# First attention: scores as 64x64 pieces, and the rotary exchange of halves by DMA in place of a projection

## The edit

Scores are made for two blocks at a time. Queries are stored densely; each matmul takes 64 rows (one head) and 64 columns (one block's queries), 16 matmuls of 128 columns a pair, into the four quarters of two banks: bank by head of the pair, half of the partitions by block. Every later step of an "s" then holds one head parity of two blocks. The projection with exchanged weights goes. VectorE multiplies the context keys by cosines and by signed sines, four DMAs of 32 partitions exchange the halves of the sine product, and GpSimd adds. The remaining projections and copies go by two head pairs (512 columns) at once, and all engines' orders in a slot change. The clearing of the query tiles goes, the fill of the DRAM buffer goes in 27 pieces in place of 14, and the experts' weights are loaded at the end of the stage, not at its start.

```diff
--- before.py
+++ after.py
...
@@ -136,13 +136,19 @@
         kvu = [sb(f"kvu{i}", [P, GB * D]) for i in range(2)]
         kvT = [sb(f"kvT{i}", [P, GB * P]) for i in range(2)]
         qbd_all = sb("qbd_all", [P, 2 * PAIRS * GB * P])
+        qh_all = [qbd_all[:, i * PAIRS * GB * P:i * PAIRS * GB * P + PAIRS * GB * S] for i in range(2)]
+        qh = [[qh_all[i][:, p * GB * S:(p + 1) * GB * S] for p in range(PAIRS)] for i in range(2)]
         qbd = [[qbd_all[:, (PAIRS * i + p) * GB * P:(PAIRS * i + p + 1) * GB * P] for p in range(PAIRS)]
                for i in range(2)]
         kk_all = sb("kk_all", [P, 2 * PAIRS * GB * P])
         kk = [[kk_all[:, (PAIRS * i + p) * GB * P:(PAIRS * i + p + 1) * GB * P] for p in range(PAIRS)]
               for i in range(2)]
-        rc = [sb(f"rc{i}", [P, GB * S]) for i in range(2)]
-        rs = [sb(f"rs{i}", [P, GB * S]) for i in range(2)]
+        kk_x = [kk_all.rearrange("p (i a b k) -> p i a b k", i=2, a=PAIRS, b=GB)[:, i, :, :, 0:S] for i in range(2)]
+        kk_l = [kk_all.rearrange("p (i a b k) -> p i a b k", i=2, a=PAIRS, b=GB)[:, i, :, :, S:2 * S]
+                for i in range(2)]
+        rc = [sb(f"rc{i}", [P, 2 * GB * S]) for i in range(2)]
+        ru = [sb(f"ru{i}", [P, 2 * GB * S]) for i in range(2)]
+        rs = [sb(f"rs{i}", [P, 2 * GB * S]) for i in range(2)]
         st6 = sb("st6", [P, GB * 6])
         mv = [sb(f"mv{i}", [P, GB * 2]) for i in range(2)]
         ve = sb("ve", [P, 2 * GB])
@@ -405,16 +412,15 @@
             sp.dma_start(rowb[:], rows.partition_broadcast(P)).then_inc(rows_in, 16)
             sp.dma_start(pw[:], proj_w).then_inc(weights_in, 16)
             sp.dma_start(xo[:], xo_w).then_inc(weights_in, 16)
-            load_kv(2, 0)
-            load_kv(3, 1)
-            sp.dma_start(x1[:], x_tiles).then_inc(x_in, 16)
-            sp.dma_start(colv[:], cols).then_inc(ffn_in, 16)
-            sp.dma_start(fw[:], ffn_w).then_inc(ffn_in, 16)
-            load_kv(4, 0)
-            load_kv(5, 1)
-            sp.dma_start(w1s[:], moe_w1).then_inc(moe_in, 16)
-            sp.dma_start(w2s[:], moe_w2).then_inc(moe_in, 16)
-            sp.wait_ge(fill_set, 2)
+
+            def swap(m):
+
+                v = m % 2
+                sp.wait_ge(rope_mul, m + 1)
+                wait(sp, rope_done, m - 1)
+                for z in range(4):
+                    sp.dma_start(rs[v][32 * (z ^ 1):32 * (z ^ 1) + 32, :],
+                                 ru[v][32 * z:32 * z + 32, :]).then_inc(rope_swap[v], 16)
 
             def fill(n):
                 a, b = n * FILL_BLOCKS * P, (n + 1) * FILL_BLOCKS * P
@@ -422,11 +428,32 @@
                              fillb.rearrange("p (n w) -> p n w", n=1).to_broadcast([P, FILL_BLOCKS, ROW])
                              ).then_inc(filled, 16)
 
-            for g in range(6, GROUPS):
-                load_kv(g, g % 2)
-                fill(g - 6)
-            for n in range(GROUPS - 6, FILLS):
-                fill(n)
+            def bulk(n):
+
+                if n < FILLS:
+                    fill(n)
+                    return
+                if n == FILLS:
+                    sp.dma_start(colv[:], cols).then_inc(ffn_in, 16)
+                    sp.dma_start(fw[:], ffn_w).then_inc(ffn_in, 16)
+                dst, src = ((w1s, moe_w1), (w2s, moe_w2))[(n - FILLS) // 2]
+                part = slice((n - FILLS) % 2 * 2048, (n - FILLS) % 2 * 2048 + 2048)
+                sp.dma_start(dst[:, part], src[:, part]).then_inc(moe_in, 16)
+
+            load_kv(2, 0)
+            swap(0)
+            load_kv(3, 1)
+            swap(1)
+            sp.dma_start(x1[:], x_tiles).then_inc(x_in, 16)
+            sp.wait_ge(fill_set, 2)
+            for g in range(GROUPS - 1):
+                swap(2 * g + 2)
+                if g + 4 < GROUPS:
+                    load_kv(g + 4, g % 2)
+                bulk(2 * g)
+                swap(2 * g + 3)
+                bulk(2 * g + 1)
+            bulk(2 * GROUPS - 2)
 
 
             sp.wait_ge(sorted_out, 16 * TILES)
@@ -451,8 +478,6 @@
             pool.memset(negh[:], -0.5).then_inc(ones_set, 1)
             pool.memset(ones128[:], 1.0).then_inc(ones128_set, 1)
             for i in range(2):
-                for p in range(PAIRS):
-                    pool.memset(qbd[i][p][:], 0.0)
                 pool.memset(vb[i][:], 0.0).then_inc(zeros_set, 1)
 
             pool.wait_ge(zeros_set, 2)
@@ -495,13 +520,13 @@
                 pool.tensor_tensor(z, z, lnb.rearrange("p (b d) -> p b d", b=1).to_broadcast([P, GB, D]),
                                    ALU.add).then_inc(kvn_ready, 1)
 
-            def rope_add(n, g, par, p):
-                pool.wait_ge(rope_mul, n + 1)
-                if p == 0:
-                    wait(pool, s_psum, GB * (g - 1))
-                dst = kk[par][p].rearrange("p (b k) -> p b k", b=GB)[:, :, 0:S]
-                pool.tensor_tensor(dst, rc[p % 2].rearrange("p (b k) -> p b k", b=GB),
-                                   rs[p % 2].rearrange("p (b k) -> p b k", b=GB), ALU.add).then_inc(rope_done, 1)
+            def rope_add(m, g, par, v):
+                pool.wait_ge(rope_mul, m + 1)
+                pool.wait_ge(rope_swap[v], 64 * (g + 1))
+                if v == 0:
+                    wait(pool, s_psum, 2 * (g - 1))
+                pool.tensor_tensor(kk_x[par][:, 2 * v:2 * v + 2], rc[v].rearrange("p (a b k) -> p a b k", a=2, b=GB),
+                                   rs[v].rearrange("p (a b k) -> p a b k", a=2, b=GB), ALU.add).then_inc(rope_done, 1)
 
             def normalise(s, q):
                 pool.wait_ge(recip_done, s + 1)
@@ -513,12 +538,12 @@
                 s, g, jj = UN * i + j, 2 * i + j // GB, j % GB
                 if jj == 0 and valid(g + 2, GROUPS):
                     ln_scale(g + 2, j // GB)
+                if jj == 2 and valid(g + 2, GROUPS):
+                    ln_affine(g + 2, j // GB)
+                if jj >= 2 and valid(g + 1, GROUPS):
+                    rope_add(2 * (g + 1) + jj - 2, g + 1, (j // GB + 1) % 2, jj - 2)
                 if valid(s, B):
                     normalise(s, j % 2)
-                if valid(g + 1, GROUPS):
-                    rope_add(GB * (g + 1) + jj, g + 1, (j // GB + 1) % 2, jj)
-                if jj == 2 and valid(g + 2, GROUPS):
-                    ln_affine(g + 2, j // GB)
 
             pipeline(pool, slot)
 
@@ -636,17 +661,16 @@
                                           bias=nmax[q][:, p:p + 1], accum_out=esum[q][:, p:p + 1])
                 last.then_inc(exp_done, 1)
 
-            def queries(n, g, par, p):
-                act.wait_ge(qkl_psum, n + 1)
-                if p == 0:
-                    wait(act, s_psum, GB * (g - 1))
-                src = bQ[:, 0:GB * S].rearrange("p (b q) -> p b q", b=GB)
-                dst = qbd[par][p].rearrange("p (b h q) -> p b h q", b=GB, h=2)
-                for h in range(2):
-                    act.activation(dst[64 * h:64 * h + 64, :, h, :], src[64 * h:64 * h + 64], ACT.Copy,
-                                   scale=float(XD) ** -0.5)
-                act.activation(kk[par][p].rearrange("p (b k) -> p b k", b=GB)[:, :, S:2 * S],
-                               bQ[:, GB * S:2 * GB * S].rearrange("p (b q) -> p b q", b=GB),
+            def q_copy(m, g, par, v):
+                act.wait_ge(qkl_psum, 2 * m + 1)
+                if v == 0:
+                    wait(act, s_psum, 2 * (g - 1))
+                act.activation(qh_all[par][:, v * 2 * GB * S:(v + 1) * 2 * GB * S], bQ[:], ACT.Copy,
+                               scale=float(XD) ** -0.5).then_inc(qkl_done, 1)
+
+            def kl_copy(m, g, par, v):
+                act.wait_ge(qkl_psum, 2 * m + 2)
+                act.activation(kk_l[par][:, 2 * v:2 * v + 2], bQ[:].rearrange("p (a b q) -> p a b q", a=2, b=GB),
                                ACT.Copy).then_inc(qkl_done, 1)
 
             def u_copy(s, i, j):
@@ -655,21 +679,22 @@
                 if j % 2 == 1:
                     wait(act, o_psum, t - 1)
                 q = ((j - 1) // 2) % 2
-                dst = uT[q].rearrange("p (h b q) -> p h b q", h=XH, b=2)[:, :, (j - 1) % 2, :]
-                act.activation(dst, bU[:].rearrange("p (h q) -> p h q", h=XH), ACT.Copy).then_inc(u_done, 1)
+                r = (j - 1) % 2
+                act.activation(uT[q][:, r * 512:(r + 1) * 512], bU[:], ACT.Copy).then_inc(u_done, 1)
 
             def kvT_copy(g, par):
                 act.wait_ge(kvT_psum, g + 1)
                 wait(act, qkl_psum, GB * (g - 1))
-                wait(act, kxr_psum, GB * (g - 1))
+                wait(act, kxr_psum, 2 * (g - 1))
                 act.activation(kvT[par][:], bX[:], ACT.Copy).then_inc(kvT_ready, 1)
 
             def slot(i, j):
                 s, g, jj = UN * i + j, 2 * i + j // GB, j % GB
                 if valid(s, B):
                     exps(s, j % 2)
-                if valid(g + 1, GROUPS):
```

(148 more changed lines are left out.)

## What the kernel has to compute

```python
# xattn: b = 64 blocks, 64 context rows (x of this function), 64 latent rows (latents), DIM 128, 8 heads of 64
xn = layer_norm(x, gamma_x, beta_x); ln = layer_norm(latents, gamma_l, beta_l)
q = (ln @ Wq).reshape(b, m, h, d)
k_x, v_x = split(xn @ Wkv); k_l, v_l = split(ln @ Wkv)
neg_half = concatenate([-k_x[..., half:], k_x[..., :half]], axis=-1)
k_x = k_x * cos + neg_half * sin              # rotary, per head
k = concatenate([k_x, k_l]); v = concatenate([v_x, v_l])      # 128 keys
attn = softmax(einsum('bhid,bhjd->bhij', q * d ** -0.5, k))   # 64 x 128 for each block and head
x = x + einsum('bhij,bhjd->bhid', attn, v) @ Wo
# then: layer norm, second attention (16 heads of 8, S = 64), top-1 of 8 experts
# (128 -> 512 -> 128 each), residual sums; all float32
```

## Baseline

| | |
|---|---|
| time, median of 3 runs | 742.7 us (734.44 to 743.64) |
| profiled execution: time, span | 744.28 us, 742.4 us |
| granted TensorE clock, mean of the span | 0.953 |
| TensorE busy, whole span | 646.6 us (87%) |
| busy in 150 to 200 us (first attention): PE, DVE, ACT, POOL | 46.30, 25.87, 27.38, 23.14 us |
| busy in 200 to 250 us: PE, DVE, ACT, POOL | 46.31, 27.30, 31.12, 25.84 us |
| fills of the DRAM buffer | 14 of 2441.5 KB, 11.7 us from issue to landing |

### Profiler output for the unedited kernel

The page is one execution under the profiler, slowest core; times in us unless marked ns, Lnnn a source line. Parts: engine busy times, 40 slices in busy tenths (PEclk is TensorE's granted clock), DMA queues, the critical chain, the costliest instruction groups (busy, mean ns, idle before and its releaser), DMA issues.

```text
span 742.4 us, 17580 instructions
## 1 busy us (share of the span) xinstructions
PE 646.6 (87%) x5155; PEld 513.1 (69%) x5156; DVE 414.5 (56%) x1287; ACT 383.0 (52%) x1178; POOL 377.6 (51%) x530
## 2 busy tenths in 40 slices
PE   2899898998989899899879999999899849888883
PEld 1587777787777787778744776676666635777773
DVE  1355555454555545554435888577788634554552
ACT  1466556655556555556524667356576412444441
POOL 6255355545445445345225577358787672333332
PEclk9999999999999999999999999689999968999997
DMA  5305423555433456980000000000000112222220
GB/s 182 143 16 224 150 66 102 149 149 149 120 95 91 140 149 175 288 224 1 2 0 1 4 2 1 2 3 30 16 31 31 36 47 92 74 74 58 71 64 8
DMA packets 46326, 60.49 MB, mean 81 GB/s; under 512 B 2612, under 2 KB 41783, under 8 KB 45632
## 3 DMA queue, kind: packets, MB, share of 16 engines
q1 hardware_dynamic: 43488, 53.49, 24.8%
q0 software_dynamic: 2784, 6.32, 2.4%
HBM read 18.49 MB, written 41.77 MB: 81 GB/s over the span
## 4 chain that ended last, share of the span: by engine, by line
PE 58%; DVE 15%; issue 10%; POOL 7%; DVEq 5%; DMA 3%; ACT 1%; SPq 1%; POOLq 0%; ACTq 0%
PE bank L1170 8%; PE bank L1162 6%; PE bank L1147 6%; DVEq L380 4%; PE bank L1234 4%; PE bank L1155 3%; PE bank L1288 3%; PE bank L1136 3%; PE bank L1258 3%; PE bank L1135 3%; PE bank L1138 3%; PE bank L1244 3%; PE bank L1139 3%; POOL pr L509 2%; DVE st L784 1%
## 5 line engine op out<-in xcount | busy, mean ns | idle before, releaser
L635 ACT ACTIVATE pr<-bank,nmax 128x128 f32<-128x128 f32 x256 | 90.4, 365 | 89.7 <-DVE nmax L816 89.7
L509 POOL TENSOR_TENSOR pr<-pr,rsum 128x512 f32<-128x512 f32 x64 | 66.5, 1039 | 112.1 <-DVE rsum L837 112.1
L614 POOL DMA_INDIRECT out<-qbd_all,ids x39 | 38.3, 983 | 76.2 <-DVE qbd_all L1081 75.6
L1147 PEld LDWEIGHTS bank<-kk_all,qbd_all 128*128 128x128 f32 x512 | 65.0, 192 | 15.8 <-issue 10.1
L1170 PEld LDWEIGHTS bank<-wvo,uT 128*128 128x128 f32 x512 | 62.2, 192 | 17.0 <-issue 15.5
L1162 PE MATMUL bank<-prT,kvu 128*128 128x512 f32 x128 | 67.1, 606 | 4.2 <-DVE prT L822 4.2
L816 DVE TENSOR_REDUCE nmax<-bank 128x4 f32<-128x512 f32 x64 | 44.2, 691 | 42.7 <-PE bank L1147 42.3
L1147 PE MATMUL bank<-kk_all,qbd_all 128*128 128x128 f32 x512 | 67.7, 275 | 0.1
L1170 PE MATMUL bank<-wvo,uT 128*128 128x128 f32 x512 | 62.4, 275 | 0.7 <-ACT uT L659 0.7
L1155 PE MATMUL bank<-cst,pr 128*128 128x128 f32 x256 | 39.6, 278 | 25.3 <-POOL pr L509 25.3
L646 ACT ACTIVATE qbd_all<-bank 64x256 f32<-64x256 f32 x128 | 48.2, 376 | 24.2 <-PE bank L1136 23.3
(11 more groups left out here) (156 smaller groups left out, 1532.7 us busy)
## 6 DMA issues: line engine op xcount, KB each, us to landing
sorted_rows<-fillb SPq DMA_DIRECT2D x14, 2441.5 KB, 11.7
kvraw<-kv_rows SPq DMA_DIRECT2D x16, 256.0 KB, 2.8
qbd_all<-sorted_rows SPq DMA_DIRECT2D x27, 128.5 KB, 2.0
x<-x_tiles SPq DMA_DIRECT2D x1, 2048.0 KB, 7.8
w1s<-moe_w SPq DMA_DIRECT2D x1, 2048.0 KB, 8.8
w2s<-moe_w SPq DMA_DIRECT2D x1, 2048.0 KB, 12.2
kk_all<-sorted_rows SPq DMA_DIRECT2D x12, 128.5 KB, 2.1
rowb<-rows SPq DMA_DIRECT2D x1, 1024.0 KB, 8.0
```

Source lines behind the costliest of these rows:

```text
L509: pool.tensor_tensor(pv, pv, rsum[q][:, 0:PAIRS].rearrange("p (a k) -> p a k", k=1) .to_broadcast([P, PAIRS, P]), ALU.mult).then_inc(p_nor ...
L635: last = act.activation(pr[q][:, p * P:(p + 1) * P], bS[q][:, p * P:(p + 1) * P], ACT.Exp, bias=nmax[q][:, p:p + 1], accum_out=esum[q][:, ...
L1147: last = pe.matmul(bS[q][:, p * P:(p + 1) * P], qbd[par][p][:, b * P:(b + 1) * P], kk[par][p][:, b * P:(b + 1) * P], start=True, stop=True)
```

## A guess before measuring

TensorE was taken to nearly bound the first attention, its savings mostly becoming waits. Pairs summed to 21.5 to 22.6 us a group against 21.8, -5 to +13 us over the stage; the start returns 2 or 3: 740 us, 714 to 764.

## Timing with the edit

Slower: a run takes 3.3% more time than it did.

The changed kernel takes 762.47 us (median of 4 runs, 759.93 to 763.81) against 738.57 us (median of 4) for the kernel before on the same chip: ratio 1.033, 95% interval 1.0271 to 1.0389. It is slower, although TensorE has less to do. Medians are of all executions of a kernel; ratios are taken from the fast ones alone, those within 1.5% of the kernel's fastest.

A forecast was written before the change was run, and what follows sets the result against it.

The forecast's parts named there:

- TensorE's savings turn into waits: First attention: of TensorE savings worth 30 to 53 us if all counted, most become waits; group-start idle 1.89 to about 3 us.
- the first pair: A group's first two blocks: 10.5 to 11.2 us, with TensorE idle about 3 us behind the chain from scores to normalisation.
- the second pair: A group's last two blocks: 11.0 to 11.4 us; key projection, values and next projection wait for queries copied after four exponentials.
- The sum of 21.5 to 22.6 us a group: Both pairs of a group together, against 21.8 us before: -5 to +13 us over the first attention stage.
- the base: First attention before the change: 147 exponentials between 100 and 300 us, four a block, so 21.8 us a group.
- the scores: First attention's scores by pairs, 32 passes: estimated 1.0 to 1.7 us a pair, saving 0.2 to 1.6 us a group.
- The named risk: Exchanges wait behind fills and GpSimd adds before normalising: each group loses 1.5 us more, giving 766 us.
- the start: Start of the stage: no clearing and a smaller load give back 2 or 3 us.

## Afterwards

### Why the prediction was wrong: the new idle time also cost the clock

The prediction was 740 us, no change of note, with a range up to 764 us; the kernel became 3.3% slower, 762.47 us against 738.57.

**Main cause.** The change takes about 3 us of TensorE work out of each group of four blocks, but two chains through the other engines set the group's length, and the work turned into idle time. TensorE idles 3.16 us once a group, where it idled 1.89 us, and behind it the granted clock falls (0.58 on average over 4.1 us) in every group, against three groups of ten before. Transposes then take 0.81 us for 0.44 and outputs 3.25 us for 1.79, 1.8 us a group. With the idle time filled by useless matmuls the clock stayed at 1.00, a group took 22.18 us in place of 23.82, and the kernel 746.98 us. That is 15.5 us of the 24 us lost; the ratio to the kernel before went from 1.033 to 1.0077, and in the changed stage 21.0 us of 25.9 us came back. A group before was 22.24 us on average, 21.7 with the clock undisturbed, so even with the clock kept the change gained nothing worth naming there. Of the stage's other 4.9 us, 2.6 us lie ahead of its first scores; what is left of the difference between the medians, some 4 us, no run explains.

**Right: TensorE's savings turn into waits.** The prediction said that a chain of maximum, copy, statistics, power and normalisation would hold the first transposes of a group, with about 3 us of idle time. From the first scores of a group to those transposes it was 6.86 us before, 6.80 after, and 6.84 with only the fourth projection removed from the old kernel (within 0.2 us of this in every group read): the chain's length, with less work of TensorE in it. With the statistics moved behind the chain it was 5.02 us, and the first pair (a group's first two blocks) fell from 12.5 or 12.7 us to 9.6 or 9.8, of which 1.6 us was the clock that stayed up.

**Right: the second pair.** It was put at 11.0 to 11.4 us, for the query copy behind four exponentials, and measured 11.21 us; a group's last two blocks took 10.05 us before. The projection waits 1.34 us for that copy. No run took this wait away alone, so that it sets the pair's length is read from the trace.

**Wrong, the step that failed: the first pair at 10.5 to 11.2 us.** It put the price of the idle time on TensorE's clock at nothing, with matmuls at the full rate behind the wait; the pair measured 12.53 to 12.70 us. With the idle time filled it was 10.90 to 11.08 us, inside that term's range. The sum of 21.5 to 22.6 us a group also held then (22.18), and missed without (23.82). The price was in the trace of before: in three groups of ten the block with the wait took 9.50 us in place of 7.72 or 7.81, with projections behind the 1.89 us wait at half rate. The prediction read the idle time of a single, undisturbed group. That 762.47 us still lies under the 764 us that bounded the range is luck: the forecast's own sum went no further than 13 us over the time of before, and the room above it was for another mechanism, the exchanges.

**Slightly wrong: the base.** 147 exponentials in 200 us gave 21.8 us a group; counted from scores to scores it was 22.24 us, since a count in a window cuts blocks at both ends.

**Right: the scores.** Sixteen matmuls of 64x64 took 1.08 us a pair, in the 1.0 to 1.7 us forecast from quarter-array matmuls of another stage, against 1.78 us for two batches. The maximum (0.69 us) and the exponentials (0.37 us each) behind them take as long as before. That is what the Trainium skill says (TensorEngine Tiling (Array Packing), PSUM Bottleneck): tiling speeds up the array, not the engines that empty PSUM; the trace agrees with these numbers.

**The named risk did not occur.** The way to 766 us was that exchanges wait behind the fills and cost 1.5 us a group. With the exchange and the waits for it taken out, and nothing else, the kernel took 759.18 us and a group 23.84 us against 23.82 with it. The time came near 766 us by another mechanism.

**Wrong: the start.** It was to give back 2 or 3 us. The first scores started at 35.18 us against 33.56: the saved clearing did not show, and the first exchanges, which nothing hides, cost about 2 us (33.17 us without them).

### What to carry to other kernels

Work taken off the busiest engine pays only where that engine is what ends last: measure from the start of the work that feeds a chain to the first instruction that waits for it, and if that length is the chain's, the saving becomes idle time. On TensorE price idle time twice: look in the trace of before for the groups in which the clock fell behind the same wait, and put a longer wait between that share and all of them. Here a wait of 2.3 us still cost the clock in four groups of eleven, and one of 3.16 us in every group. Shorten or re-order the chain first, for every pair of blocks, since the next chain takes over at once: with the statistics moved behind the chain the first pair fell by 2.9 us, 1.6 us of it clock, and the second rose by 0.6 to 2.2.

### What the hardware showed that was not expected

- Twelve passes of useless matmuls (2.75 us in a group of 22 us) made the kernel 15.5 us faster, by holding the granted clock at 1.00.
- Behind waits of 1.80 and 1.89 us, which alternate, the clock fell in three of ten like groups, each time behind the 1.89 us; with one projection less and waits of 2.23 and 2.32 us, in four of eleven; behind 3.15 to 3.21 us, in all ten.
- An exchange of 32-partition quarters by four DMAs of 64 KB, in one queue with fills of 1285 KB, landed in 2.0 us (median) and, as the run without it shows, cost nothing in the steady state (23.84 us a group against 23.82).
- VectorE's 128x128 scaling of the rows took 512 ns a piece on average after, 341 ns before, at the same size. The mean hides one long piece: in the group looked at the second of four took 1065 ns and the others 317 to 335 ns, and GpSimd's normalisation (1.05 us) ran at the same time; before, all 36 took 336 to 346 ns. Why was not tried.
